# A language-model tower kernel: three-part state input in the token stage, and a reordered start of the expert stage

## The chip, the cores and the metric

The kernel runs on one core of a Trainium2 chip. One core has a matrix engine (TensorE, PE in the profile; PEld are its weight loads), a vector engine (VectorE, DVE), an activation engine (ScalarE, ACT), a general engine (GpSimd, POOL) and an engine that only issues transfers (SyncE, SP), each with its own instruction stream; they meet through semaphores. The metric is the device time of one execution in microseconds, the median of three executions.

## The reference, cut to what matters

The model takes 4 sequences of 512 tokens (2048 tokens, width 256) through an embedding with four state-space layers (the token stage), a second state-space block, a slot-attention block, a gated convolution block and a mixture of 8 experts, each added to the running state `h`. The change touches the token stage and the border between the convolution block and the experts:

```python
def _layer(x, W_in_l, cw, cb, WB, WC, Dv, Wo, g, b):
    x_in, x_gate = split(x @ W_in_l.T)                  # 256 -> 512 + 512
    u = silu(causal_conv4(x_in, cw) + cb)
    Bu = u @ WB.T                                       # 512 -> 64: the state input
    h_t = 0.95 * h_{t-1} + 0.05 * Bu_t                  # scan over the 512 tokens
    y = (hs @ WC.T + Dv * u) * silu(x_gate)             # 64 -> 512
    z = y @ Wo.T + x
    return layernorm(z) * g + b
...
scores = softmax(layernorm(h) @ Wg.T)                   # experts: router over 8
w, idx = top_k(scores, 2); w = w / w.sum()
y = sum over the two chosen experts: w * (W2 (silu(W1 x) * (W3 x)))
```

## The kernel before

**Token stage.** A batch is one sequence of 512 tokens; a layer has four, so there are 16 steps, and a step n works on three or four batches at once, as a pipeline. Each engine runs its own list of work for a step, written out in `pipeline`: the first layer and the drain are unrolled, the other three layers are a loop. TensorE's list in a full step is: turn batch n by transposes (L194); the state output of batch n-2, parts 2 and 3 (`output_of_state`, through `split_product`, L39); the state input of batch n-1 (L205), four products with 64 columns of weights; the output product of batch n-2 (L219), sixteen products; the eight projections of batch n (L39), each of six products; the state output of batch n-1, parts 0 and 1. `split_product` writes an f32 product as three one-pass products of a value's high part (rounded to `F32R`) and low part (what is left). The state input and the output product are plain f32 products.

VectorE makes low parts, the convolution (three instructions at L408 for each part m), the scan (L356), the gate's input `yt` (L330) and the layer norm. ScalarE makes high parts (L260, L250, L267), the first tap `acc` (L297), the silu of the gate (`sg`, L302) and `u` (L283). GpSimd multiplies `yt` by the gate (`yg`, L447) and makes the low part of expert weights (`expert_low`, L460), which has nothing to do with the token stage but is done beside it. `yt` has two buffers: part 3 of `yt` waits until part 1 of `yg` has been read from the other.

The first step of a layer (s = 0) also splits the layer's input weights: ScalarE copies `w_in_high` after it has copied the turned input, and VectorE makes `w_in_low` (L323) after the gate input. TensorE needs both only at the first projection, behind the output product.

**Convolution and expert stages.** The convolution stage also routes the tokens, one batch later: for batch b-1 it makes the normalised rows, the router's logits, the choice (`dve_choose`, L1774 to L1802), the place of each row among its expert's (`pe_ranks`, then `dve_place`, L1808 to L1813), and GpSimd scatters the rows to `expert_rows` in DRAM, 8 indirect transfers for a batch. In the last batch's turn `pe_ranks` and `dve_place` come after all four products with `w_cp` (L1960). The stage ends when all scatters so far have landed; then come the semaphores' clearing and a barrier.

The expert stage starts with the routing of the last batch (the same functions), its scatter, then tables on VectorE (L2302 to L2322), then GpSimd gathers tiles of 128 rows (`s_xt`, L2377), and TensorE runs 39 tiles through the expert weights. SyncE first writes `h` out (L2177, five transfers) and then loads the weights of one expert after another (L2188), two transfers each, where each pair waits for the last one to land.

## Time and profile before

| | us |
|---|---|
| median of 3 executions | 1907.85 (1906.18 to 1908.68) |
| profiled execution | 1904.4, its span 1902.5 |
| token stage, from 0 to | 474.57 |
| second state-space and slot stages, to | 1319.30 |
| convolution stage, to | 1562.18 |
| expert stage, to | 1902.50 |
| a full step of the token stage (296.30 to 322.43) | 26.13 |

The profile's page has for each engine the time in which it was busy, and a chain of waits followed back from the last instruction. The timeline lists instructions in order of time: start, duration, engine, line, operation, output and inputs, the count where equal neighbours are merged, and in brackets how long the engine had been idle before and what ended that. All starts are microseconds from the span's start. Stage borders are read as the first instruction behind a barrier.

### The profile page before, as it was taken

The numbers are of one execution on the slowest core, as the hardware profiler recorded it, in microseconds if no ns is written. First come the engines' busy times: TensorE is split into PE (matmuls) and PEld (weight loads), VectorE is DVE, ScalarE is ACT, GpSimd is POOL, SyncE is SP. The second block draws the span as 40 slices with busy tenths as digits, with TensorE's granted clock in tenths as the row PEclk, the third lists the DMA queues.
The fourth block names the chain that finished last, engine by engine and source line by source line (L and its number), as shares of the span: only waits on it lengthen the run. The fifth ranks groups of instructions, "written<-read, shape, count | busy, mean of one in ns | idle before, by whom it ended". The sixth has DMA issues, their size and how long they took to land. (4 is left out here: it accounts for less than half of the span.)

```text
span 1902.5 us, 24967 instructions
## 1 busy us (share of the span) xinstructions
PE 1544.1 (81%) x8006; PEld 1170.1 (62%) x8006; DVE 1175.2 (62%) x2127; ACT 818.7 (43%) x1353; POOL 700.7 (37%) x578
## 2 busy tenths in 40 slices
PE   5999999995578797696786786575999863999997
PEld 3767676774256575675765552154777543888886
DVE  4788788776389998999996631045445423343433
ACT  4444344440569869679783131012322121232322
POOL 6353435343055755656775200000001122333332
PEclk9999999998779899899899797788999985999999
DMA  5433343331100000000000809912930028664221
GB/s 192 169 121 137 142 148 154 128 123 47 36 1 1 2 1 1 1 1 1 2 1 1 322 1 373 377 54 60 297 91 15 14 81 336 210 222 133 37 38 25
DMA packets 59030, 194.77 MB, mean 102 GB/s; under 512 B 9536, under 2 KB 36544, under 8 KB 41696
## 3 DMA queue, kind: packets, MB, share of 16 engines
q1 hardware_dynamic: 49120, 176.69, 25.4%
q0 software_dynamic: 9792, 16.60, 4.2%
q8 instruction: 63, 1.03, 0.2%
q14 instruction: 55, 0.45, 0.1%
HBM read 128.09 MB, written 65.18 MB: 102 GB/s over the span
## 5 line engine op out<-in xcount | busy, mean ns | idle before, releaser
L936 DVE TENSOR_TENSOR_SCAN s_hs<-s_dA,bank 128x512 f32<-128x512 f32 x256 | 301.4, 1204 | 13.2 <-ACT s_dA L795 8.6
L652 PE MATMUL bank<-ident,s_w 128*128 128x128 f32 x1024 | 173.2, 297 | 46.6 <-DVE s_hs L936 35.4
L663 PE MATMUL bank<-ident,s_hs 128*128 128x128 f32 x1024 | 171.6, 295 | 48.3 <-DVE s_hs L936 27.4
L1047 POOL TENSOR_TENSOR s_w<-s_dtxT,s_bc 128x512 f32<-128x512 f32 x128 | 133.1, 1042 | 154.2 <-PE bank L652 149.4
L663 PEld LDWEIGHTS bank<-ident,s_hs 128*128 128x128 f32 x1024 | 130.2, 152 | 81.1 <-DVE s_hs L936 46.8
L795 ACT ACTIVATE s_dA<-s_dt,s_neg_a 128x512 f32<-128x512 f32 x256 | 172.9, 713 | 8.9 <-DVE s_hs L936 8.9
L39 PE MATMUL bank<-s_w,s_xT 128*128 x702 | 172.1, 390 | 2.6 <-DVE s_hh L2338 1.3
L652 PEld LDWEIGHTS bank<-ident,s_w 128*128 128x128 f32 x1024 | 128.4, 152 | 68.3 <-DVE s_hs L936 41.5
L39 PE MATMUL bank<-xT,w_in_high 128*128 128x512 f32 x512 | 165.3, 398 | 2.9 <-DVE xT L343 2.0
L1056 POOL TENSOR_TENSOR s_y<-s_y,s_part 128x512 f32<-128x512 f32 x120 | 154.4, 1288 | 29.7 <-ACT s_part L807 29.3
L408 DVE SCALAR_TENSOR_TENSOR acc<-bank,taps,acc 128x511 f32<-128x511 f32 (+2 forms) x192 | 143.2, 746 | 25.9 <-ACT acc L297 21.3
L39 PEld LDWEIGHTS bank<-s_w,s_xT 128*128 128x128 f32 x702 | 126.3, 191 | 26.5 <-issue 4.9
L219 PE MATMUL bank<-w_out,yg 128*128 128x256 f32 x512 | 119.9, 394 | 19.5 <-POOL yg L447 19.3
L219 PEld LDWEIGHTS bank<-w_out,yg 128*128 128x128 f32 x512 | 99.7, 197 | 47.2 <-issue 21.5
L447 POOL TENSOR_TENSOR yg<-yt,sg 128x512 f32<-128x512 f32 x64 | 87.4, 1387 | 86.3 <-DVE yt L330 60.1
L39 PEld LDWEIGHTS bank<-xT,w_in_high 128*128 128x128 f32 x512 | 97.1, 190 | 25.3 <-DVE xT L343 2.4
L39 PE MATMUL bank<-s_w,s_hT 128*128 (+1 forms) x702 | 100.5, 291 | 1.9 <-DVE s_hT L2354 1.9
L39 PE MATMUL bank<-xT,w_in_low 128*128 128x512 f32 x256 | 100.4, 392 | 0.0
L814 ACT ACTIVATE s_w<-s_dtxT,s_bc 128x512 f32<-128x512 f32 x128 | 91.5, 717 | 6.1 <-PE bank L652 5.8
L807 ACT ACTIVATE s_part<-bank,s_bc 128x512 f32<-128x512 f32 x120 | 81.5, 679 | 29.0 <-PE bank L663 18.6
L2274 ACT ACTIVATE s_hT<-bank 128x512 fp32r<-128x512 f32 x39 | 23.3, 598 | 163.1 <-PE bank L2227 163.1
L297 ACT ACTIVATE acc<-bank,taps 128x512 f32<-128x512 f32 x64 | 50.0, 780 | 100.5 <-PE bank L39 100.5
(352 smaller groups left out, 2965.0 us busy)
## 6 DMA issues: line engine op xcount, KB each, us to landing
s_w<-expert_parts SPq DMA_DIRECT2D x16, 2176.0 KB, 12.3
s_W<-in_s_W SPq DMA_DIRECT2D x32, 1024.0 KB, 19.7
expert_rows<-s_pad SPq DMA_DIRECT2D x8, 2193.0 KB, 21.9
expert_low<-in_s_w SPq DMA_DIRECT2D x16, 1088.0 KB, 5.0
expert_parts<-expert_high SPq DMA_DIRECT2D x16, 1088.0 KB, 4.0
expert_parts<-expert_low SPq DMA_DIRECT2D x16, 1088.0 KB, 4.0
s_Wg<-in_s_Wg SPq DMA_DIRECT2D x16, 1024.0 KB, 20.8
w_in<-in_W_inT SPq DMA_DIRECT2D x4, 1024.0 KB, 7.1
```

The source lines that it names most:

```text
L39: mm = pe.matmul(out, a, b, start=(start and i == 0), stop=(stop and i == len(terms) - 1))
L219: mm = pe.matmul(bank[PT[j]][:, t * D:(t + 1) * D], yg[:, s % 2, k, (2 * j + t) * P:(2 * j + t + 1) * P], w_out[:, k, :], start=(k == 0), ...
L408: dve.scalar_tensor_tensor(acc[:, m % 2, j:T], pb[:, 0:T - j], taps[:, 4 * m + 3 - j:4 * m + 4 - j], acc[:, m % 2, j:T], ALU.mult, ALU.add ...
L447: pool.tensor_tensor(yg[:, s % 2, m, :], yt[:, m % 2, :], sg[:, s % 2, m, :], ALU.mult).then_inc(yg_ready, 1)
L652: mm = pe.transpose(input_bank(g, c)[:, t * P:(t + 1) * P], w[:, g % 2, t, c * P:(c + 1) * P], ident[:, :])
L663: mm = pe.transpose(state_bank(g, t)[:, c * P:(c + 1) * P], hs[:, g % 2, c, t * P:(t + 1) * P], ident[:, :])
L795: act.activation(dA[:, (g * MI + c) % AHEAD, :], dt[:, b % 2, c, :], ACT.Exp, scale=neg_a[:, c, g % S:g % S + 1]).then_inc(dA_ready, 1)
L807: act.activation(to, state_bank(g, t)[:, :], ACT.Copy, scale=bc[:, b % 2, t, S + s:S + s + 1]).then_inc(part_ready, 1)
L814: act.activation(w[:, g % 2, t, :], dtxT[:, b % 2, t, :], ACT.Copy, scale=bc[:, b % 2, t, g % S:g % S + 1]).then_inc(w_act, 1)
L936: dve.tensor_tensor_scan(hs[:, g % 2, c, :], dA[:, (g * MI + c) % AHEAD, :], input_bank(g, c)[:, :], 0.0, ALU.mult, ALU.add).then_inc(hs_r ...
L1047: pool.tensor_tensor(w[:, g % 2, t, :], dtxT[:, b % 2, t, :], bc[:, b % 2, t, g % S:g % S + 1].broadcast_to([P, INNER]), ALU.mult).then_in ...
L1056: pool.tensor_tensor(y[:, b % 2, t, :], y[:, b % 2, t, :], part[:, t // 2, :], ALU.add).then_inc(part_added, 1)
```

## The change

In the token stage the state input becomes a split product as well. The two parts of the weights stand side by side in `w_b_parts` (64 columns each), so that one product of the high part of `u` fills 128 rows of the result, those of the high weights above and those of the low weights below; the low part of `u` is multiplied by the high weights only. These are eight one-pass products of 512 columns in place of four f32 products. The scan then runs over 128 partitions, two half states, and the state output multiplies them with `w_c` stacked twice. ScalarE computes the high part of `u` by a second silu, GpSimd subtracts to get the low part (`low_u`). The first projection of a step, and its convolution part, move ahead of the output product; in a layer's first step the split of `w_in` moves ahead of the turned input. On GpSimd `expert_low` moves ahead of the variance and waits for the layer norm.

In the convolution stage `h` is written out as batches become ready, `pe_ranks` and `dve_place` of the last turn come after the second `w_cp` product, and the stage no longer waits for the scatters. In the expert stage the weight loads wait for the scatters of the first three batches, and TensorE gets products of `ident` by itself, whose result nothing reads, between the steps of the routing.

```diff
-        w_b = sb("w_b", [P, MI, N])
-        w_c, w_c5, w_c_high, w_c_low = sb("w_c", [N, INNER]), sb("w_c5", [N, INNER]), sb("w_c_high", [N, INNER], F32R), sb("w_c_low", [N, INNER], F32R)
+        w_b, w_b_parts = sb("w_b", [P, MI, N]), sb("w_b_parts", [P, MI, 2 * N], F32R)
+        w_c, w_c_high, w_c_low = sb("w_c", [2 * N, INNER]), sb("w_c_high", [2 * N, INNER], F32R), sb("w_c_low", [2 * N, INNER], F32R)
-        decay = sb("decay", [N, T])
-        xT, u, sg, hs, yg = sb("xT", [P, 2, 2, KD, T], F32R), sb("u", [P, 2, MI, T]), sb("sg", [P, 2, MI, T]), sb("hs", [N, T]), sb("yg", [P, 2, MI, T])
-        hs_parts = sb("hs_parts", [N, 2, 2, T], F32R)
+        decay = sb("decay", [2 * N, T])
...
-                    at(pe, u_ready, MI * n)
+                    at(pe, u_low, MI * n - 1)
                     at(pe, hs_ready, n - 1)
                     if s == 1:
-                        pe.wait_ge(w_b_loaded, l * 16 + 16)
+                        at(pe, w_b_split, l * 2 + 2)
+                    for k in range(MI - 1):
+                        pe.matmul(bank[PB][:, :], w_b_parts[:, k, :], u_parts[:, 0, k, :], start=(k == 0), stop=False)
                     for k in range(MI):
-                        mm = pe.matmul(bank[PB][0:N, :], w_b[:, k, :], u[:, (s + 1) % 2, k, :], start=(k == 0), stop=(k == MI - 1))
-                    mm.then_inc(bu_psum, 1)
+                        if k == MI - 1:
+                            at(pe, u_low, MI * n)
+                        pe.matmul(bank[PB][0:N, :], w_b_parts[:, k, 0:N], u_parts[:, 1, k, :], start=False, stop=False)
+                    pe.matmul(bank[PB][:, :], w_b_parts[:, MI - 1, :], u_parts[:, 0, MI - 1, :], start=False, stop=True).then_inc(bu_psum, 1)
...
+                def project(m):
+                    at(pe, p_conv, n * MI + m - 1)
+                    for k in range(KD):
+                        mm = split_product(pe, bank[PP[m % 2]][:, :], w_parts(k, m * P), x_parts(s, k), k == 0, k == KD - 1)
+                    mm.then_inc(p_psum, 1)
+                    at(pe, g_ready, n * MI + m)
+                    for k in range(KD):
+                        mm = split_product(pe, bank[PG][:, :], w_parts(k, INNER + m * P), x_parts(s, k), k == 0, k == KD - 1)
+                    mm.then_inc(g_psum, 1)
+                if new:
+                    at(pe, xT_ready, n + 1)
+                    if s == 0:
+                        at(pe, w_in_split, l * 2 + 2)
+                    project(0)
                 if old:
                     at(pe, yg_ready, MI * (n - 1))
-                    if new:
-                        at(pe, xT_ready, n + 1)
-                    else:
+                    if not new:
...
+                    for m in range(1, MI):
+                        project(m)
...
-                if isinstance(l, int) and s == 0:
+                if s == 0:
                     split_w_in()
                 at(act, xT_psum, n + 1)
                 at(act, g_psum, n * MI - MI)
                 for k in range(KD):
                     act.activation(xT[:, s % 2, 0, k, :], bank[PT[k]][:, :], ACT.Copy).then_inc(xT_high, 1)
-                if not isinstance(l, int) and s == 0:
-                    split_w_in()
                 if s == 1:
-                    act.wait_ge(w_c_loaded, l * 16 + 16)
+                    act.wait_ge(w_c_loaded, l * 32 + 32)
                     at(act, y_psum, n * MI - MI)
-                    act.activation(w_c5[:, :], w_c[:, :], ACT.Copy, scale=INP).then_inc(w_c_scaled, 1)
-                    at(act, w_c_scaled, l + 1)
-                    act.activation(w_c_high[:, :], w_c5[:, :], ACT.Copy).then_inc(w_c_split, 1)
+                    act.activation(w_c_high[:, :], w_c[:, :], ACT.Copy, scale=INP).then_inc(w_c_split, 1)
...
+                    if m == 0:
+                        at(act, bu_psum, n)
+                    act.activation(u_parts[:, 0, m, :], acc[:, m % 2, :], ACT.Silu).then_inc(u_high, 1)
...
+                if s == 0:
+                    act.wait_ge(w_b_loaded, l * 16 + 16)
+                    at(act, bu_psum, n)
+                    act.activation(w_b_parts[:, :, 0:N], w_b[:, :, :], ACT.Copy).then_inc(w_b_split, 1)
...
+                    if not isinstance(l, int) and s == 0:
+                        split_w_in(l)
...
-                    dve.tensor_tensor_scan(hs[:, :], decay[:, :], bank[PB][0:N, :], 0.0, ALU.mult, ALU.add).then_inc(hs_made, 1)
+                    dve.tensor_tensor_scan(hs[:, :], decay[:, :], bank[PB][:, :], 0.0, ALU.mult, ALU.add).then_inc(hs_made, 1)
...
+                if new:
+                    if s == 0:
+                        at(dve, taps_set, l + 1)
+                    convolve(0)
...
+                        at(dve, w_b_split, l * 2 + 1)
+                        dve.tensor_tensor(w_b_parts[:, :, N:2 * N], w_b[:, :, :], w_b_parts[:, :, 0:N], ALU.subtract).then_inc(w_b_split, 1)
+                    for m in range(1, MI):
+                        convolve(m)
...
+            def low_u(n, s, ms):
+                for m in ms:
+                    at(pool, u_high, n * MI + m + 1)
+                    at(pool, u_ready, n * MI + m + 1)
+                    at(pool, bu_psum, n)
+                    pool.tensor_tensor(u_parts[:, 1, m, :], u[:, s % 2, m, :], u_parts[:, 0, m, :], ALU.subtract).then_inc(u_low, 1)
             def step(l, s, n, new, mid, old, last):
                 if old:
                     gate(n - 2, s, (2, 3))
+                if mid:
+                    if last:
+                        at(pool, x_ready, n - 2)
+                    at(pool, e_high, n)
+                    pool.tensor_tensor(split[:, (s + 1) % 2, :].bitcast(F32R), split[:, (s + 1) % 2, :], high[:, (s + 1) % 2, :], ALU.subtract).then_inc(e_low, 1)
+                if old:
                     at(pool, var, n - 1)
                     at(pool, rstd_ready, n - 2)
                     pool.tensor_tensor(ve[:, s % 2, :], mv[:, s % 2, :, 1], K["eps"][:, 0:TT], ALU.add).then_inc(veps, 1)
                     at(pool, veps, n - 1)
                     at(pool, x_ready, n - 3)
                     pool.tensor_tensor(rstd[:, s % 2, :], ve[:, s % 2, :], K["mhalf"][:, 0:TT], ALU.pow).then_inc(rstd_ready, 1)
+                if new:
+                    low_u(n, s, (0, 1, 2))
                 if mid:
-                    at(pool, e_high, n)
-                    pool.tensor_tensor(split[:, (s + 1) % 2, :].bitcast(F32R), split[:, (s + 1) % 2, :], high[:, (s + 1) % 2, :], ALU.subtract).then_inc(e_low, 1)
                     at(pool, o_psum, 2 * n - 4)
-                    gate(n - 1, s + 1, (0, 1))
+                    gate(n - 1, s + 1, (0,))
+                if new:
+                    low_u(n, s, (3,))
+                if mid:
+                    gate(n - 1, s + 1, (1,))
...
+            for b in range(B - 1):
+                at(sp, h_ready, 2 * b + 2)
+                sp.dma_start(out[b * T:(b + 1) * T, :].rearrange("(t p) d -> p t d", p=P), h[:, b, :, :]).then_inc(route.out_started, 16)
+            sp.dma_start(out[B * T:B * T + P, :], h[:, B, 0, :]).then_inc(route.out_started, 16)
...
-                if b:
-                    route.pe_ranks(pe, b - 1)
+                    if b and m == (MI - 1 if more else 1):
+                        route.pe_ranks(pe, b - 1)
                 if more:
...
+                    if b and not more and m == 1:
+                        route.dve_place(dve, b - 1)
                 if more:
                     gated(b + 1, (2, 3))
-                if b:
...
             route.pool_scatter(pool, B - 2)
-            pool.wait_ge(route.scattered, 16 * 2 * TT * (B - 1))
...
-            for b in range(B):
-                sp.dma_start(out[b * T:(b + 1) * T, :].rearrange("(t p) d -> p t d", p=P), h[:, b, :, :]).then_inc(out_started, 16)
-            sp.dma_start(out[TOK:TOK + P, :], h[:, B, 0, :]).then_inc(out_started, 16)
+            sp.dma_start(out[TOK - T:TOK, :].rearrange("(t p) d -> p t d", p=P), h[:, B - 1, :, :]).then_inc(route.out_started, 16)
+            sp.wait_ge(route.scattered, 16 * 2 * TT * (B - 1))
...
+            def keep_busy(n):
+                for _ in range(n):
+                    pe.matmul(bank[5][:, 0:P], ident[:, :], ident[:, :], start=True, stop=True)
+            keep_busy(12)
             route.pe_turn(pe, B - 1)
+            keep_busy(4)
             route.pe_logits(pe, B - 1)
+            keep_busy(16)
...
+            keep_busy(80)
             pe.wait_ge(table_ready, 3)
...
-            pool.wait_ge(route.scattered, 16 * 2 * TT)
+            pool.wait_ge(route.scattered, 16 * 2 * TT * B)
```

How rows stand now. In the pieces below the first word is the line in its own program; `[waits ...]` names the semaphores. On TensorE in the third step of the first layer, before, from the state input (L205) on:

```order
L205 MATMUL bank<-u,w_b 64x512 [waits hs_ready,u_ready]
L205 MATMUL bank<-u,w_b 64x512 x3
L219 MATMUL bank<-w_out,yg 128x256 [waits w_out_loaded,xT_ready,yg_ready]
L219 MATMUL bank<-w_out,yg 128x256 x15
L39 MATMUL bank<-xT,w_in_high 128x512 [waits p_conv,xT_ready]
L39 MATMUL bank<-xT,w_in_low 128x512
```

The same place now, the state input (L208 to L213) and what follows it:

```order
L208 MATMUL bank<-u_parts,w_b_parts 128x512 [waits hs_ready,u_low]
L208 MATMUL bank<-u_parts,w_b_parts 128x512 x2
L212 MATMUL bank<-u_parts,w_b_parts 64x512 x3
L212 MATMUL bank<-u_parts,w_b_parts 64x512 [waits u_low]
L213 MATMUL bank<-u_parts,w_b_parts 128x512
L39 MATMUL bank<-xT,w_in_high 128x512 [waits p_conv,xT_ready]
L39 MATMUL bank<-xT,w_in_low 128x512
```

The wait for `xT_ready` now stands directly behind the state input, and the output product (L240) comes ten rows of projection later:

```order
L39 MATMUL bank<-xT,w_in_high 128x512 x2
L39 MATMUL bank<-xT,w_in_low 128x512
L39 MATMUL bank<-xT,w_in_high 128x512
L240 MATMUL bank<-w_out,yg 128x256 [waits w_out_loaded,yg_ready]
L240 MATMUL bank<-w_out,yg 128x256 x15
L39 MATMUL bank<-xT,w_in_high 128x512 [waits p_conv]
```

The output product has lost its own wait for `xT_ready`; it has kept the one for `yg_ready`. On GpSimd, before, in the fourth step of the first layer (the first two `yg` of the four belong to the step before):

```order
L447 TENSOR_TENSOR yg<-yt,sg 128x512 x4
L454 TENSOR_TENSOR ve<-mv,eps 128x4
L457 TENSOR_TENSOR rstd<-ve,mhalf 128x4
L460 TENSOR_TENSOR expert_low<-expert_low,expert_high 128x2176
L447 TENSOR_TENSOR yg<-yt,sg 128x512 x2
```

And now (L478 is `low_u`, L470 the gate):

```order
L478 TENSOR_TENSOR u_parts<-u,u_parts 128x512
L470 TENSOR_TENSOR yg<-yt,sg 128x512 x3
L487 TENSOR_TENSOR expert_low<-expert_low,expert_high 128x2176
L491 TENSOR_TENSOR ve<-mv,eps 128x4
L494 TENSOR_TENSOR rstd<-ve,mhalf 128x4
L478 TENSOR_TENSOR u_parts<-u,u_parts 128x512 x3
L470 TENSOR_TENSOR yg<-yt,sg 128x512
```

One `low_u` stands between the two gates of a batch, three stand ahead of them. On TensorE at the end of the convolution stage and the start of the expert stage, before:

```order
L1960 MATMUL bank<-s_f,s_w_cp 128x512 x8
L1718 MATMUL bank<-s_both,s_tri 128x32
L1719 MATMUL bank<-s_before,ones 128x32
L1971 MATMUL bank<-s_w_out,s_r 128x256 x16
L1836 UNCONDITIONAL_BRANCH
L2192 UNCONDITIONAL_BRANCH
L1702 MATMUL bank<-ident,s_rows 128x128 x8
L1711 MATMUL bank<-s_wg,s_xnT 128x8 x8
```

And now:

```order
L2007 MATMUL bank<-s_f,s_w_cp 128x512 x4
L1760 MATMUL bank<-s_both,s_tri 128x32
L1761 MATMUL bank<-s_before,ones 128x32
L2007 MATMUL bank<-s_f,s_w_cp 128x512 x4
L2018 MATMUL bank<-s_w_out,s_r 128x256 x16
L1878 UNCONDITIONAL_BRANCH
L2239 UNCONDITIONAL_BRANCH
L2244 MATMUL bank<-ident 128x128 x12
L1744 MATMUL bank<-ident,s_rows 128x128 x8
L2244 MATMUL bank<-ident 128x128 x4
L1753 MATMUL bank<-s_wg,s_xnT 128x8 x8
L2244 MATMUL bank<-ident 128x128 x16
```

The two rank products (L1760, L1761) have moved two `w_cp` products up; 12, 4 and 16 products of `ident` stand around the turn and the logits, and 80 more behind the last ranks.

## Rows read from the trace of the kernel before

**Rows 1.** Windows: us, busy of PE, PEld, DVE, ACT, POOL, granted clock, DMA.
```profile
1562.18:1603.93 41.75, 8.32 (x34) 7.00 (x35) 17.46 (x95) 5.60 (x8) 13.83 (x15) 0.50 0.89 323
296.30:322.43 26.13, 25.86 (x110) 18.93 (x109) 20.90 (x40) 11.33 (x16) 11.14 (x7) 1.00 0.44 173
331.39:337.00 5.61, 5.61 (x18) 4.66 (x19) 3.87 (x10) 2.54 (x2) 0.00 (x0) 0.70 0.39 160
```

**Rows 2.** Timeline of one full step, and the next step's start.
```profile
295.31 0.62 ACT L283 ACTIVATE u<-acc 128x512 f32<-128x512 f32 x1
297.32 2.55 POOL L447 TENSOR_TENSOR yg<-yt,sg 128x512 f32<-128x512 f32 x2 [4.62 <-DVE yt L330]
298.90 3.65 PE L205 MATMUL bank<-u,w_b 128*64 128x512 f32 x8
302.82 7.17 PE L219 MATMUL bank<-w_out,yg 128*128 128x256 f32 x32 [0.27 <-POOL yg L447]
309.63 0.58 PE L39 MATMUL bank<-xT,w_in_high 128*128 128x512 f32 x1
313.91 4.90 POOL L460 TENSOR_TENSOR expert_low<-expert_low,expert_high 128x2176 fp32r<-128x2176 f32 x1
320.84 0.49 PE L39 MATMUL bank<-hs_parts,w_c_high 64*128 64x512 f32 x1
```

**Rows 3.** Timeline of the third layer change, step 322.43 to 352.67.
```profile
322.75 0.63 ACT L283 ACTIVATE u<-acc 128x512 f32<-128x512 f32 x1 [0.69 <-DVE acc L408]
324.62 1.92 ACT L260 ACTIVATE w_in_high<-w_in 128x2048 fp32r<-128x2048 f32 x1
324.70 1.27 DVE L343 TENSOR_TENSOR xT<-bank,xT 128x512 fp32r<-128x512 f32 x2
326.71 4.56 POOL L447 TENSOR_TENSOR yg<-yt,sg 128x512 f32<-128x512 f32 x2 [0.71 <-DVE yt L330]
327.21 2.93 DVE L323 TENSOR_TENSOR w_in_low<-w_in,w_in_high 128x2048 fp32r<-128x2048 f32 x1
331.39 8.86 PE L219 MATMUL bank<-w_out,yg 128*128 128x256 f32 x32 [2.72 <-POOL yg L447]
351.09 0.49 PE L39 MATMUL bank<-hs_parts,w_c_high 64*128 64x512 f32 x1
```

**Rows 4.** Timeline of the token stage's drain and the barrier.
```profile
448.40 4.78 POOL L460 TENSOR_TENSOR expert_low<-expert_low,expert_high 128x2176 fp32r<-128x2176 f32 x1
458.33 9.05 PE L219 MATMUL bank<-w_out,yg 128*128 128x256 f32 x32 [8.28 <-POOL yg L447]
474.57 1.40 DVE L486 BATCH_NORM_STATS2 s2n_st<-h 128x6 f32<-128x256 f32 x4 [1.15 <-PEq L2419]
```

**Rows 5.** Timeline of the end of the convolution stage.
```profile
1539.44 1.41 DVE L2101 SCALAR_TENSOR_TENSOR s_r<-bank,s_par,s_r 128x512 f32<-128x512 f32 x2
1547.60 0.96 POOL L1828 DMA_INDIRECT expert_rows<-s_rows,s_slots  x1 [19.64 <-DVE s_slots L1813]
1553.70 0.69 DVE L2109 TENSOR_TENSOR h<-bank,h 128x512 f32<-128x512 f32 x1 [2.76 <-PE bank L1971]
```

**Rows 6.** Timeline: logits in the convolution stage, then the start of the expert stage.
```profile
1531.81 1.85 PE L1711 MATMUL bank<-s_wg,s_xnT 128*128 128x8 f32 x16
...
1566.87 1.97 PE L1702 MATMUL bank<-ident,s_rows 128*128 128x128 f32 x8 [13.21 <-DVE s_rows L1761]
1570.01 3.58 PE L1711 MATMUL bank<-s_wg,s_xnT 128*128 128x8 f32 x16 [1.17 <-ACT s_xnT L1726]
1580.32 1.04 POOL L1828 DMA_INDIRECT expert_rows<-s_rows,s_slots  x1 [14.93 <-DVE s_slots L1813]
1597.54 1.00 POOL L2377 DMA_INDIRECT s_xt<-expert_rows,s_xrow  x1 [7.31 <-DMA expert_rows<-s_rows,s_slots]
1603.93 6.42 PE L39 MATMUL bank<-s_w,s_xT 128*128 x18 [1.13 <-DVE s_xT L2347]
```

**Rows 7.** The tile `expert_rows`, 1540 to 1560: issue to landing of its transfers.
```profile
DMA to landing us min/median/max: 2.4/2.5/2.7
```

68 lines of the change are left out of this document (30 added, 38 removed).

## The prediction, made before the changed kernel was run

> **What bounds the kernel now.** I read the busy times by window first, then the timeline of a full step, of a layer change, of the drain, and of the way from the convolution stage into the experts. In a full step of the token stage TensorE is busy for 25.86 of 26.13 us at a granted clock of 1.00, VectorE for 20.90, ScalarE for 11.33 and GpSimd for 11.14 [rows 1]; its one wait on another engine's result to be seen in the rows is 0.27, for `yg` [rows 2]. So there TensorE's own work is the time, and what is taken from it counts in full, until another engine is late. At a layer change it is not: TensorE waits 2.72 us for `yg`, and then runs 5.61 us at 0.70 of the clock [rows 1, 3]. In the drain it waits 8.28 us for `yg`, which stands behind `expert_low` on GpSimd [rows 4]. At the end of the convolution stage GpSimd has waited 19.64 for the slots when it starts the third batch's scatter [rows 5]. From 1562.18 to 1603.93 TensorE is busy for 8.32 of 41.75 us, at 0.50 (1.2 GHz): this stretch is a chain through routing, scatter and gather [rows 1, 6].
>
> **A full step.** P is the time when the projections are done and the state output begins: 320.84 for the step shown, and 320.84 - 26.13 = 294.71 for the one before [rows 1, 2]. Between 309.63 and 320.84 run 48 one-pass products: 11.21 / 48 = 0.234 us each [rows 2]. The eight of the new state input therefore take 1.87 in place of 3.65, 1.78 less. If nothing else is late, the state input starts at P + 4.19 (298.90) as now and ends at P + 6.06, the first projection (12 products, 2.80) ends at P + 8.86, the output product takes 309.63 - 302.82 = 6.81, and the other 36 projection products 8.41: a step of 24.08, 2.05 less.
>
> What is late next is `yg`, which the output product needs. On GpSimd there now stand, in a row, `low_u` 2, `yg` 0, `low_u` 3, `yg` 1, then `yg` 2 and 3 of the batch ahead. `low_u` 2 needs the second silu of part 2: the first starts at 295.31, P + 0.60, each is 0.62 [rows 2], so P + 1.84. A `yg` is 2.55 / 2 = 1.27 [rows 2]. A `low_u` is not in the trace. It reads and writes as many elements as a `yg`; `expert_low`, a subtraction of the same kind, took 4.90 for 2176 columns [rows 2], 1.15 for 512. The other end is a `yg` beside VectorE's `w_in_low`, 4.56 / 2 = 2.28 [rows 3]. I take 1.27. Six of these are 7.6, and with 0.2 for the two hand-overs, my allowance, the last `yg` is there at P + 9.7, where TensorE could start at P + 8.86. The output product then starts at P + 9.7, and the step is 9.7 + 6.81 + 8.41 = 24.9: 1.2 less, not 2.05. GpSimd carries four more operations, 11.14 + 5.1 = 16.2 of 24.9, but they come at the wrong moment. `yt` 3 waits for `yg` 1, and so later than before, and the scan stands behind it on VectorE; by its busy time (20.90 of 24.9) VectorE can still keep up, with 4.0 to spare. ScalarE has four more silus, 2.5, in a step where it was busy for 11.33: its list for one part (0.62 twice, the first tap, the gate's silu) is about as long as the 2.7 that TensorE needs for a part. I cost it at nothing; if its cover were gone, it would be some 0.2 a step. Scan, high and low of the state on 128 partitions in place of 64 cost nothing, as their length is the 512 columns.
>
> There are 16 steps: the first two have no output product ahead, three (n = 4, 8, 12) are layer changes, and 11 are full ones. 11 x 1.2 = 13.2 less. I leave the start at nothing (a microsecond either way): GpSimd now does four `low_u` before the first state input, which itself is shorter.
>
> **A layer change.** Before, the output product started at 331.39, P + 10.55, and the step took 351.09 - 320.84 = 30.25, of which 8.86 - 7.17 = 1.7 are the lower clock [rows 2, 3]. Now the split is ahead: ScalarE's last two silus end at P + 1.91 + 0.63 + 0.62 = P + 3.2, `w_in_high` (1.92) at 5.1, `w_in_low` (2.93) at 8.0, the low part of the turned input (1.27) at 9.3, with the small copy of the taps rather at 10 [rows 3]. The projection can run from there to P + 12.8; `yt` 2, 3 and then the last `yg` end at about P + 13.2. From P + 13.2 the step needs 15.2, that is 28.4, against 28.6 before at equal clock. So the reordering pays for itself with the first projection and no more: nothing for the three. TensorE still waits about 3 us, so that the lower clock may come or stay away: 1.7 either way for each.
>
> At this place the trace and a rule part. The two `yg` beside `w_in_low` took 4.56, and `w_in_low` itself 2.93 [rows 3]: GpSimd was the one slowed. The Trainium skill (SBUF — State Buffer, section "SBUF: two separate sides") says that VectorE with two SBUF inputs and GpSimd take the shared port pair as an exclusive lock, and that the loser blocks for the other's whole instruction. By it `w_in_low` could also be the loser, behind a `low_u` or `yg`; that is 1.27 for each of three layer changes, 3.8 in the sum. I stay with the row.
>
> **The drain.** `expert_low` (4.78) no longer stands ahead of the gate [rows 4], but the output product ahead of it starts 9.7 - 8.1 = 1.6 later, as in a full step (302.82 is P + 8.1 [rows 2]). 4.8 - 1.6 = 3.2 less. Token stage: 13.2 + 3.2 = 16.4 less.
>
> **Into the experts.** The last `dve_place` now follows the two `r2` operations that end at 1539.44 + 1.41 = 1540.85, and lasts a microsecond; its scatters start near 1542, not at 1547.60 [rows 5], and end their issue near 1552 (8 in 9.9, since the issue of the last batch's runs from 1580.32 to 1597.54 - 7.31 = 1590.23 [rows 6]). With no wait for their landing the stage ends with VectorE's `h`, 1553.70 + 0.69 = 1554.39, plus the barrier, 1.15 at the end of the token stage [rows 4, 5]: 1555.5 in place of 1562.18, 6.6 less. The place operations lie between products that VectorE waits for, and cost nothing.
>
> In the expert stage the filling products keep TensorE at full clock, if they do what they are there for. The turn then takes half of 1.97, and the logits 1.85, as in the convolution stage, in place of 3.58 [rows 6]: 1.0 + 1.7 = 2.7 less. An f32 product of 256 columns is 6.81 / 16 = 0.43 [rows 2], so one of `ident` with 128 is 0.21. The first 12 take 2.6 and lie in 1566.87 - 1562.18 = 4.7; the 4 take 0.9 and lie in 1.17; the 16 take 3.4 and lie in the 6.7 from the logits' end, 1573.59, to the first scatter [rows 6]. The 80 take 17 and end before the first gathered rows are there. So the scatter starts 18.14 - 2.7 = 15.4 after the stage's start, 9.3 earlier than before in all. What comes behind it I take as it was: the gather starts 7.31 after the last scatter's issue, when the weight transfers filled the queues [rows 6]; a scatter with the queues free landed in 2.5 [rows 7], so the bounds are 4.8 less and, with the weights now starting earlier, some 4 more. The first up product (18 products) falls from 6.42 to 18 x 0.234 = 4.2, 2.2 less [rows 2, 6]. Head: 9.3 + 2.2 = 11.5 less. The 39 tiles and the end stay.
>
> **The sum.** 16.4 + 11.5 = 27.9 less. The sum is against the profiled execution, 1904.4, which gives 1876.5; that execution is 3.45 under the median of 1907.85, and from the median it is 1880. That is the predicted time.
>
> **The rivals.**
> - TensorE stays the bound, because GpSimd's low parts are quicker (1.15 or less) and the gates hide: 11 x 2.05 + 4.8 - 0.8 = 26.6 in the token stage, 38 in all, 1870. For it: the chain misses TensorE's time by only 0.8. Against: six operations in a row with nothing to spare.
> - The clock falls in the full steps too. TensorE now waits 0.8 in each; after a wait of 2.72 the rows show 0.70 and 1.7 lost [rows 1, 3]; after one of 0.27 they show 1.00 [rows 1, 2]. 11 x 1.7 = 18.7 back: 1899.
> - The head gives only its earlier start, since the scatters and the gather wait for weight transfers either way, or the clock is low again when the gathered rows come: 6.6 in place of 11.5, 1885.
> - Slower: GpSimd's six operations collide with VectorE's in each step as they do with `w_in_low`, at 2.28 each. The chain grows by 6 x 1.0 = 6, 11 x 6 = 66, for 1946. It decides from 1.7 an operation on (27.9 / 11 = 2.5 a step). Against: only the convolution, `yt` and the turned input lie beside them, which lay beside `yg` before at 1.27.
> - The change does nothing measurable: the savings are eaten by a slower VectorE list behind the late `yt` 3, about 2.5 a step; 1907.
>
> **How the numbers follow.** My forecast has 0.52, the full TensorE gain 0.13, the lower clock 0.14, the smaller head 0.14, the slower case 0.04, no change 0.03. The forecast's own bounds (the landing, 1.7 for each layer change, 1.15 to 1.5 for a `low_u`) give 1868 to 1890; the lower clock in part of the steps takes it to 1894, the full gain to 1866. 1866 to 1894 holds 8 in 10. A measurement of this kernel tells 0.2% (3.8 us) from no change. Faster by more than that: 0.52 + 0.13 + 0.14 + 0.14 = 0.93; within: 0.03; slower: 0.04.
>
> **What the profile would show.** Right: full steps of 24.9, an idle of about 0.8 before the output product with `yg` as its releaser, `low_u` near 1.27; layer changes of 28 to 30; a drain without the wait of 8.28; the expert stage's start some 23 us earlier than before (16.4 + 6.6), a granted clock near 1.00 from there, and 15 from the start to the first scatter. Wrong: steps of 24.1 (no wait) or 26 and more (VectorE or ScalarE named as releaser), a granted clock below 1.00 in full steps, filling products that run on when the rows have come, or a gather more than 10 behind the last scatter.

## The result, and where the time went

| | before | after |
|---|---|---|
| median of five runs, us | 1907.85 (1906.18 to 1913.74) | 1898.23 (1893.89 to 1903.10) |
| ratio | | 0.9939, 95% interval 0.9916 to 0.9961 |
| profiled execution, us | 1904.4 | 1893.89 |
| its span, us | 1902.5 | 1892.1 |
| mean granted clock | 0.916 | 0.921 |

The change gains 9.6 us where 27.9 were forecast, and 1898.23 lies outside the range of 1866 to 1894. Repeated beside the later experiments, the changed kernel measured 1896.7 against 1910.58 (0.9931, 0.9905 to 0.9957).

Both spans are cut at the same marks: the third step's first transpose, the first instruction behind the barriers that end the token stage and the convolution stage, and the first up product. Each row is the difference of a length, after minus before.

| stretch | forecast | measured |
|---|---|---|
| start, up to the third step | 0 | +13.4 (54.73 to 68.10) |
| ten full steps | -12.0 | -13.0 |
| three layer changes | 0 | +1.6 |
| last step and drain | -4.4 | -4.6 |
| stages between, code unchanged | 0 | -3.7 (844.8 to 841.1) |
| convolution stage | -6.6 | -6.9 (242.8 to 235.9) |
| expert stage up to the first up product | -2.7 | +2.3 (41.75 to 44.04) |
| from there to the end | -2.2 | +0.6 |
| sum | -27.9 | -10.4 |

Two rows carry the miss: the start and the head of the expert stage. What was forecast in detail came out close.

The timeline of a full step of the changed kernel, to be read beside [rows 2] (columns: start, duration, engine, line, operation and tiles, idle before and its releaser):

```profile
303.55 1.27 POOL L478 TENSOR_TENSOR u_parts<-u,u_parts 128x512 fp32r<-128x512 f32 x1 [1.43 <-ACT u_parts L294]
304.69 0.50 PE L39 MATMUL bank<-hs_parts,w_c_high 128*128 128x512 f32 x1 [0.65 <-DVE yt L346]
304.78 1.30 POOL L470 TENSOR_TENSOR yg<-yt,sg 128x512 f32<-128x512 f32 x1
306.05 1.28 POOL L478 TENSOR_TENSOR u_parts<-u,u_parts 128x512 fp32r<-128x512 f32 x1
306.19 0.84 PE L208 MATMUL bank<-u_parts,w_b_parts 128*128 128x512 f32 x3
306.87 1.09 PE L212 MATMUL bank<-u_parts,w_b_parts 128*64 128x512 f32 x4
307.30 3.82 POOL L470 TENSOR_TENSOR yg<-yt,sg 128x512 f32<-128x512 f32 x3
311.18 7.17 PE L240 MATMUL bank<-w_out,yg 128*128 128x256 f32 x32 [0.28 <-POOL yg L470]
```

The low part of u takes the 1.27 that was estimated, and GpSimd runs six operations without a gap until the output product can start. TensorE also waits 0.65 earlier in the step, for VectorE's `yt`. The windows of this step, of the last layer change and of the expert stage's head (busy time of each engine, then granted clock, DMA share and GB/s):

```profile
303.00:327.74 24.74, 23.82 (x109) 19.37 (x108) 21.28 (x40) 13.06 (x21) 16.39 (x11) 1.00 0.48 188
327.74:357.41 29.67, 25.14 (x109) 20.26 (x108) 25.36 (x43) 15.16 (x23) 18.61 (x11) 0.94 0.32 123
1548.92:1592.96 44.04, 32.01 (x258) 30.71 (x259) 17.44 (x95) 5.59 (x8) 13.82 (x15) 0.88 0.84 323
```

A step is 24.74, against 24.9 forecast and 26.13 before, still at full clock. In the last line TensorE is busy for 32.01 us where it was busy for 8.32 [rows 1], at 0.88 instead of 0.50; and yet the stretch has grown from 41.75 to 44.04.

**The start.** VectorE and GpSimd in the changed kernel:

```profile
26.71 7.07 POOL L462 TENSOR_TENSOR h<-h,positions 128x1024 f32<-128x1024 f32 x3
27.23 8.05 DVE L430 TENSOR_TENSOR w_b_parts<-w_b,w_b_parts 128x256 fp32r<-128x256 f32 x1
33.74 1.25 POOL L478 TENSOR_TENSOR u_parts<-u,u_parts 128x512 fp32r<-128x512 f32 x1
35.20 4.53 DVE L400 SCALAR_TENSOR_TENSOR acc<-bank,taps,acc 128x511 f32<-128x511 f32 x6
47.15 4.85 POOL L487 TENSOR_TENSOR expert_low<-expert_low,expert_high 128x2176 fp32r<-128x2176 f32 x1
47.36 4.66 DVE L367 COPY d_vec<-par 128x4 f32<-128x4 f32 x1
51.94 1.21 DVE L372 TENSOR_TENSOR_SCAN hs<-decay,bank 128x512 f32<-128x512 f32 x1
```

A subtraction of 256 columns takes 8.05 us. It starts 0.5 behind GpSimd's additions and ends, at 35.28, 0.3 after GpSimd's run of four operations. A copy of four columns takes 4.66, beside `expert_low`. All of the convolution's later work, and then the scan, stand behind them on VectorE. Before, there was no such subtraction, and `expert_low` lay earlier:

```profile
27.02 7.15 POOL L439 TENSOR_TENSOR h<-h,positions 128x1024 f32<-128x1024 f32 x3
34.11 4.81 POOL L460 TENSOR_TENSOR expert_low<-expert_low,expert_high 128x2176 fp32r<-128x2176 f32 x1
38.62 0.34 DVE L351 COPY d_vec<-par 128x4 f32<-128x4 f32 x1
```

**The last layer change** after:

```profile
329.51 1.31 POOL L470 TENSOR_TENSOR yg<-yt,sg 128x512 f32<-128x512 f32 x1
331.74 2.49 DVE L339 TENSOR_TENSOR w_in_low<-w_in,w_in_high 128x2048 fp32r<-128x2048 f32 x1 [1.71 <-ACT w_in_high L271]
332.02 3.32 POOL L470 TENSOR_TENSOR yg<-yt,sg 128x512 f32<-128x512 f32 x1
334.15 1.23 DVE L357 COPY taps<-par 128x20 f32 x1
335.30 1.27 DVE L361 TENSOR_TENSOR xT<-bank,xT 128x512 fp32r<-128x512 f32 x2
336.81 0.76 PE L39 MATMUL bank<-xT,w_in_high 128*128 128x512 f32 x1 [3.88 <-DVE xT L361]
```

The `yg` issued 0.28 after `w_in_low` ends at 335.34, which is 1.27 (its own time) behind 334.07: it lay still until `w_in_low` was nearly over. The copy of the taps, issued at 334.15, ends at 335.38 with that `yg`: 1.23 for a copy that took 0.17 at the start of the program.

**The head of the expert stage.** TensorE (fillers are the products with `ident` alone; each leaves two records), then GpSimd:

```profile
1555.88 1.95 PE L1753 MATMUL bank<-s_wg,s_xnT 128*128 128x8 f32 x16 [0.28 <-ACT s_xnT L1768]
1563.56 18.11 PE L2244 MATMUL bank<-ident 128*128 128x128 f32 x160
1589.49 0.66 PE L2259 MATMUL bank<-ident,s_xt 128*128 128x128 f32 x2 [7.82 <-DMA s_xt<-expert_rows,s_xrow]
1592.96 6.91 PE L39 MATMUL bank<-s_w,s_xT 128*128 x18 [1.13 <-DVE s_xT L2403]
...
1564.87 1.04 POOL L1870 DMA_INDIRECT expert_rows<-s_rows,s_slots  x1 [12.74 <-DVE s_slots L1855]
1582.86 0.99 POOL L2433 DMA_INDIRECT s_xt<-expert_rows,s_xrow  x1 [8.08 <-DMA expert_rows<-s_rows,s_slots]
```

The scatter starts 15.95 after the stage's start (18.14 before, 15.4 forecast). But the gather waits 8.08 for its landing (7.31 before), the gathered rows come 6.6 later, the fillers have been over for 7.8 by then, and the up product takes 6.91, not 4.2.

### The profile page after: what moved, and what is told of

Its sections match the earlier page's. It is cut to its first block and busy times, and to the rows that moved or that the text cites. A ratio compares the mean times of both kernels' runs of the same rounds, so it can differ in the third digit from the quotient of the medians.

```text
span 1892.1 us, 25654 instructions
## 1 busy us (share of the span) xinstructions
PE 1543.6 (82%) x8230; PEld 1206.6 (64%) x8230; DVE 1194.9 (63%) x2131; ACT 845.1 (45%) x1417; POOL 786.6 (42%) x642
## 5 line engine op out<-in xcount | busy, mean ns | idle before, releaser
L39 PE MATMUL bank<-xT,w_in_high 128*128 128x512 f32 x512 | 176.2, 416 | 22.8 <-DVE xT L361 13.7
L39 PEld LDWEIGHTS bank<-xT,w_in_high 128*128 128x128 f32 x512 | 102.3, 200 | 48.4 <-issue 12.9
L240 PE MATMUL bank<-w_out,yg 128*128 128x256 f32 x512 | 116.1, 386 | 10.5 <-POOL yg L470 10.5
L240 PEld LDWEIGHTS bank<-w_out,yg 128*128 128x128 f32 x512 | 97.7, 193 | 29.3 <-POOL yg L470 13.7
L478 POOL TENSOR_TENSOR u_parts<-u,u_parts 128x512 fp32r<-128x512 f32 x64 | 82.5, 1289 | 69.4 <-ACT u_parts L294 69.4
L39 PE MATMUL bank<-xT,w_in_low 128*128 128x512 f32 x256 | 104.8, 409 | 0.0
L487 POOL TENSOR_TENSOR expert_low<-expert_low,expert_high 128x2176 fp32r<-128x2176 f32 x16 | 83.0, 5187 | 47.0 <-DVE h L385 47.0
L2444 POOL DMA_INDIRECT out_h<-s_yt,s_xt x39 | 61.9, 1587 | 93.0 <-DVE s_yt L2399 89.9
```

Of the source, the lines that this page charges most:

```text
L39: mm = pe.matmul(out, a, b, start=(start and i == 0), stop=(stop and i == len(terms) - 1))
L240: mm = pe.matmul(bank[PT[j]][:, t * D:(t + 1) * D], yg[:, s % 2, k, (2 * j + t) * P:(2 * j + t + 1) * P], w_out[:, k, :], start=(k == 0), ...
L478: pool.tensor_tensor(u_parts[:, 1, m, :], u[:, s % 2, m, :], u_parts[:, 0, m, :], ALU.subtract).then_inc(u_low, 1)
L487: pool.tensor_tensor(split[:, (s + 1) % 2, :].bitcast(F32R), split[:, (s + 1) % 2, :], high[:, (s + 1) % 2, :], ALU.subtract).then_inc(e_l ...
```

## Experiments

Each was timed beside the kernel before on its chip; the ratio is to that.

**The parts alone.** The token stage of the changed kernel in the kernel before, and the changed kernel with the token stage of before.

> The token stage as changed, all other stages as before. The theory from the two traces (blocking at the start): the changed token stage ends 2.6 us earlier, since full steps save 1.4 each and the first two steps lose 13.4. So this kernel is 1 to 5 us under the one before (about 1904), the second step's transposes again start near 68 (before: 54.7) and the subtraction for the low weights of w_b takes about 8 us. The rival, that the token stage alone saves what was forecast (16) and something outside it eats the gain, expects about 1892.

Measured: 1904.41, ratio 0.9963 (0.9945 to 0.9981). The third step starts at 66.69 with the subtraction at 8.07 and the copy at 4.63; the token stage ends at 473.38.

> The token stage as before, the convolution and expert stages as changed. Theory: the convolution stage ends 6.6 to 6.9 us earlier, and the expert stage itself is 2 to 3 us longer than before (340.3), because the gather meets the third expert's weight load and the first up product runs at a low clock: 4 us under the kernel before, about 1904. The rival, that the head alone gives the forecast 11.5, expects 1896 and an expert stage of 335 to 336.

Measured: 1901.99, ratio 0.995 (0.9937 to 0.9963). The expert stage takes 341.9, 1.6 more than before, and its up product starts at 42.83. The two parts save 0.37% and 0.50%, the whole 0.61%, and 0.69% when repeated: they add up within their intervals, so nothing points to an interaction of the two.

**The subtraction of w_b and the copy of D, moved.**

```diff
             split_w_in(0)
+            split_w_b(0)
+            dve.tensor_copy(d_vec[:, :], of_layer(0, slice(5 * MI, 6 * MI))).then_inc(d_set, 1)   # second run only
             embed_first()
```

> The changed kernel, but in the first layer ScalarE and VectorE split w_b right behind w_in, ahead of the first batch, when GpSimd only issues gathers. If VectorE's subtraction (two inputs in SBUF) was blocked by GpSimd's additions of the positions (8.05 us where the amount of work is 0.4), it now takes below 1 us, the second convolution part starts near 28.5 and not at 35.2, and the token stage ends 6 to 9 us earlier than in the changed kernel. If the start was late because GpSimd itself got to the low parts of u late, whatever VectorE does, it ends less than 2 us earlier. The copy of d_vec (4.66 us) may stay blocked behind expert_low or fall away with the shift.

Measured: 1889.66, ratio 0.9889 (0.9872 to 0.9906). ScalarE's copy of the high part has moved ahead too. The third step starts at 58.38, 9.7 earlier, and the token stage ends at 461.09, 10.9 earlier, more than the 6 to 9 expected. VectorE:

```profile
13.10 0.42 DVE L347 TENSOR_TENSOR w_b_parts<-w_b,w_b_parts 128x256 fp32r<-128x256 f32 x1
39.09 4.48 DVE L375 COPY d_vec<-par 128x4 f32<-128x4 f32 x1
```

The same subtraction takes 0.42 at a moment when GpSimd only issues transfers. The copy, unmoved, is now early and is held by `expert_low` all the same.

> The one before (w_b split early) and the first layer's copy of d_vec moved there too. Blocking theory: neither VectorE instruction is longer than 1 us, the scan of the first state input starts about 2 us behind it, and of the 13.4 us lost in the first two steps 10 to 12 come back: the token stage ends near 460, the kernel is 20 to 22 us under the one before (1886 to 1888). The rival (GpSimd late by its own work: four low parts and the additions) expects at most 3 of the 13.4 back.

Measured: 1887.17, ratio 0.9857 (0.9835 to 0.9879). The copy takes 0.17 and the third step starts at 54.44, at the 54.73 of the kernel before: the whole 13.4 is back. The token stage ends only 10.0 earlier. Of the 3.7 in between, 1.9 are in the last step and the drain, whose first output product took 8.86 where it took 7.17; 0.8 are in the first layer change (30.77, at a granted clock of 0.89 where it was 0.94) and 0.8 in the step behind the last one (25.56 against 24.74).

**Who holds whom.** The changed kernel with nothing moved on VectorE, but a wait on GpSimd:

```diff
             pool.wait_ge(pos_loaded, 16)
+            at(pool, w_b_split, 2)
             for b in range(1, B):
```

> The changed kernel with one wait added on GpSimd: ahead of its three long adds at the start (7.1 us) it waits until VectorE has made the lower part of w_b. Nothing moves on VectorE. Theory A (VectorE's subtraction is held only because GpSimd's adds start a moment before it, as in six profiles of this order against one where it started first and took 0.42 us): the subtraction takes 0.42 us, GpSimd's adds start behind it near 27.5 us, the third step starts near 59 us instead of 68.1 and the copy of D still takes 4.5 to 5 us beside GpSimd's expert_low; the end comes 8 to 10 us earlier than the changed kernel's. Theory B (w_b itself or something else at this place is late): the subtraction stays long, or the wait moves the whole start, and the third step still starts after 66 us.

Measured: 1886.98, ratio 0.9872 (0.9847 to 0.9897), 9.7 under the changed kernel on the same chip. VectorE and GpSimd:

```profile
27.25 0.41 DVE L430 TENSOR_TENSOR w_b_parts<-w_b,w_b_parts 128x256 fp32r<-128x256 f32 x1
27.82 7.15 POOL L463 TENSOR_TENSOR h<-h,positions 128x1024 f32<-128x1024 f32 x3 [1.09 <-issue]
39.06 0.83 DVE L367 COPY d_vec<-par 128x4 f32<-128x4 f32 x1
```

The subtraction starts at the same time as ever and takes 0.41, so its inputs were not late: what made it long was that GpSimd's run had begun before it. Here the copy of D also got ahead of `expert_low` (39.83), which was not expected, and the third step starts at 55.95.

> The changed kernel once more, on the chip and beside the runs of the others: if the subtraction of w_b is decided by which engine comes first, some 6 of 7 executions have the 8 us hold, the median stays 8 to 12 us over the run in which GpSimd waits, and an execution without the hold is some 9 us shorter. The up product of the expert stage should again start 44 us after the stage's start.

Measured: 1896.7, ratio 0.9931 (0.9905 to 0.9957); subtraction 8.13, copy 4.54, third step 67.04, up product 44.44 after the stage's start. All six times lie between 1889 and 1904, so I cannot tell an execution without the hold by its time alone. Of nine profiles with this order, eight have it (6.92 to 8.13); the ninth is the run without fillers and with held weights, below, where VectorE came first by 0.7:

```profile
26.30 0.42 DVE L430 TENSOR_TENSOR w_b_parts<-w_b,w_b_parts 128x256 fp32r<-128x256 f32 x1
27.03 7.15 POOL L462 TENSOR_TENSOR h<-h,positions 128x1024 f32<-128x1024 f32 x3
```

There the token stage ends at 461.36, without any edit to it; the seven others without an edit to it end it at 471.05 to 475.14, and four profiles of the old token stage at 474.36 to 476.81. Which engine comes first, by half a microsecond, went with some ten at the end of the stage. Each of these kernels has one profile, so it is not shown that one and the same kernel can have both orders; the run in which GpSimd waits is what shows the cause.

**The taps at a layer change.** VectorE's copy of the taps ahead of its wait for `w_in_high`.

> The changed kernel, but at the three layer changes VectorE copies the convolution's coefficients (1.23 us, ahead of the first tile's transposed copy) before it waits for the lower part of w_in, not behind it. Theory A (the copy stands on the chain that ends at TensorE's wait of 3.88 us for xT): the transposed tile comes 1.0 to 1.3 us earlier at each of three layer changes, the token stage is 3 to 4 us shorter, near 468.5 us at its end instead of 471.94. Theory B (the copy is done beside the wait for another thing, GpSimd's yg above all, so the wait only changes its name): the token stage's end moves by less than 1 us.

Measured: 1891.01, ratio 0.9907 (0.9877 to 0.9936). TensorE's wait for the turned input is 2.76 in place of 3.88, and the three changes take 28.88, 28.81 and 27.66 in place of 29.98, 31.05 and 29.67; 1.1 of each is the copy, and at the last one the window's granted clock rose from 0.94 to 1.00 as well. Of these 5.4 us the last step and the drain gave 3.2 back at a low clock (its output product 10.20 in place of 7.17). The token stage ends at 468.35, 3.6 earlier, 1.6 of it before the third step, which this edit does not touch. The theory of the copy holds; the sum over the stage is not a measure of it.

**The fillers.** 80 fillers behind the logits made 116, then all of them removed.

> The changed kernel with 116 instead of 80 filler products behind the logits, so that they last 8.1 us longer (36 at 0.226 us) and end near the first gathered rows, 40 us after the stage's start, instead of 7.8 us ahead of them. Theory A (the up product is slow because the clock fell in that gap): it takes 3.5 to 4.5 us instead of 6.9, and the end comes 2 to 3 us earlier. Theory B (something else, such as the weights still arriving, slows it): it stays above 6 us and the end stays within 1 us, or moves by what the fillers delay.

Measured: 1896.73, ratio 0.9928 (0.9901 to 0.9955). The up product takes 6.68 and starts 44.94 after the stage's start. That is a time of theory B, yet by the windows below it is the clock of theory A that makes it long. The fillers lasted until the rows came (wait 0.18), and TensorE ran the first transposes at full clock, but after them it had two gaps (1.79 for the second tile's rows, 1.33 for VectorE) and was granted 0.61 and then 0.53:

```profile
1594.00:1598.00 4.00, 2.31 (x19) 1.91 (x18) 0.42 (x1) 0.38 (x1) 0.95 (x1) 1.00 1.02 418
1598.00:1602.00 4.00, 2.39 (x7) 1.77 (x8) 0.42 (x1) 0.38 (x1) 0.00 (x0) 0.61 1.01 418
1602.00:1606.00 4.00, 4.00 (x12) 3.23 (x11) 0.00 (x0) 0.43 (x1) 0.00 (x0) 0.53 0.32 83
```

> The changed kernel without any of the filler products on TensorE (12, 4, 16 and 80 of them) that keep it busy in the head of the expert stage. Theory A (the fillers pay only for the products of the head, turn and logits, and have run out by the up product): turn and logits take 2 to 4 us more, the last scatter starts some 2 us later, as in the kernel before (18.1 us after the stage's start instead of 16.0), the up product stays at its 6.9 us, and the end comes 1 to 3 us later. Theory B (the fillers themselves delay the products behind them, and what the head gains is taken back by the transfers anyway): the end moves by less than 1 us, or comes earlier. Read from the stage's start in the profile; in the whole time the fillers are then worth under 0.2%.

Measured: 1896.7, ratio 0.9931 (0.9908 to 0.9953). The gather starts 33.88 after the stage's start (33.94 with all fillers), the up product 44.27 (44.04). The scatter that the fillers make 2.2 earlier lands at the same moment, GpSimd's wait for it being 5.82 instead of 8.08. The stage takes 343.4, against 343.2.

**The weights held.** SyncE's queue holds the second expert's weights (2.2 MB in each of two transfers) until the scatters and the first four gathers have landed:

```diff
                 need(sp, w_loaded, 32 * e)
+                if e == 1:
+                    sp.wait_ge(route.scattered, 16 * 2 * TT * B)
+                    for u in range(XR - 1):
+                        sp.wait_ge(x_gathered[u], 16)
```

> The changed kernel, but the queue of SyncE waits, ahead of the second expert's weights, until all scatters and the first four gathers have landed. Theory A (the scatter's and the gathers' transfers are slow because the weights of the experts after the first move at the same time): the last scatter is waited for by some 2.5 us instead of 8.08, the first gather's rows land some 3 us after it instead of 6.6, so TensorE gets the rows some 9 us earlier, at 32 us after the stage's start instead of 40.6, and finds its clock at full speed; the end comes 7 to 9 us earlier, near 1889 us, if the second expert's weights are still in time. Theory B (the transfers are slow by themselves, or a held queue only moves the collision): the waits stay within 1.5 us of the changed kernel's, and the time stays within 2 us of it or grows by the wait for the second expert's weights.

Measured: 1890.65, ratio 0.9914 (0.9887 to 0.9941). The DMA views of the two kernels over the same stretch (last number: median us from issue to landing), the changed kernel first:

```profile
expert_rows<-s_rows,s_slots POOLq DMA_INDIRECT x8, 7.2
s_xt<-expert_rows,s_xrow POOLq DMA_INDIRECT x8, 6.3
```

and with the weights held:

```profile
expert_rows<-s_rows,s_slots POOLq DMA_INDIRECT x8, 2.5
s_xt<-expert_rows,s_xrow POOLq DMA_INDIRECT x9, 2.8
```

The timeline of the latter:

```profile
1576.54 0.99 POOL L2437 DMA_INDIRECT s_xt<-expert_rows,s_xrow  x1 [2.61 <-DMA expert_rows<-s_rows,s_slots]
1583.86 5.66 PE L39 MATMUL bank<-s_w,s_xT 128*128 x18 [1.38 <-DVE s_xT L2407]
```

The up product starts 35.78 after the stage's start, 8.3 earlier, and the stage takes 335.8, 7.4 less, though its rows now had to wait for the last fillers. Its 5.66 are at a granted clock of 0.70.

> The changed kernel, with the second expert's weights held only until the scatters have landed, not the gathers. It parts the two collisions. If each is its own: the scatters land after 2.5 us, the gathers now start together with 2.2 MB of weights and land after 5 to 7 us, so that the first up product starts 38 to 40 us after the stage's start (44.0 with nothing held, 35.8 with both held). Rival: the first gathers, issued within 4 us, get through before the weights fill the queues, land after 3 us, and the up product starts at 36 to 37 us; then holding for the scatters is all that is needed.

Measured: 1890.2, ratio 0.9897 (0.9872 to 0.9921). Scatters land in 2.6, gathers in 6.7 again; the up product starts at 38.56. In the start of the up product 5.5 us came back with the scatter and 2.8 with the gathers.

> The kernel before, with one addition: the queue of SyncE holds the second expert's weights until the last scatters and the first four gathers have landed. It tells what the reworked head is worth when its transfers are not slowed. Theory A (the head's gain of 2.2 us up to the scatter, and the earlier up product, were eaten by the collision of transfers with weights): the last scatter lands after some 2.6 us instead of 7.31, and the expert stage takes 338 to 340 us, 2 to 4 us more than the 335.8 us of the reworked head with held weights; the whole comes 3 to 6 us earlier than before. Theory B (the old head profits as much, so the head's rework is worth nothing in the expert stage either way): the stage takes within 1 us of 335.8.

Measured: 1903.73, ratio 0.9968 (0.9947 to 0.9989). The old head with held weights: the up product starts at 36.84 and the stage takes 335.6. The reworked head with held weights took 335.8. So here theory B: with 80 fillers the rework brings the expert stage nothing that these two profiles show; its worth is the convolution stage's end.

> The changed kernel with held weights as in the run with that edit alone, and without filler products. With weights not held the fillers were worth nothing, since the scatter and the gathers landed at the same moment with and without them. Theory A (the transfers absorbed what the fillers gain): with held weights the gain arrives, so without fillers the last scatter starts 18.0 us after the stage's start instead of 16.0, the gathered rows reach TensorE 1 to 2 us later than 32.6 us, and the expert stage takes 336.5 to 338 us instead of 335.8. Theory B (fillers are worth nothing even there, as they also hold up the first rows until they end): within 0.5 us of 335.8, or under it.

Measured: 1893.38, ratio 0.9913 (0.988 to 0.9946). The gather starts at 30.50 (28.46 with fillers), the up product at 36.85 (35.78), the stage takes 336.5 (335.8): at the lower edge of theory A. The earlier issue now arrives at the up product, 1.1 us of it. Whether the stage gains is not settled: the old head, also without fillers, started its up product at 36.84 and took 335.6, so one profile each does not resolve 0.7 us.

> The kernel before once more, for a second profile of its expert stage. In the first the gathered rows landed after 2.9 us and the up product started 41.75 us after the stage's start; in the run with the same head behind the changed token stage it started at 44.46. If the first profile caught a lucky gap between two experts' weights, this one starts it at 44 to 45 us; if the old head is really better placed, at 41.5 to 42.5.

Measured: 1908.44, ratio 0.9986 (0.9972 to 1.0001). In this second profile of the kernel before, the up product starts at 43.33, with a wait of 3.19 for the second tile's rows. With the old head three profiles now stand at 41.75, 43.33 and 44.46; with the new one at 42.73 to 44.94 over nine, one of them with 116 fillers. The first was the luckiest of the three.

**Together.** All three moves on VectorE; then with the held weights and 74 fillers too.

> The changed kernel with three moves on VectorE in the token stage: the lower part of w_b and the copy of the D coefficients at the start, ahead of GpSimd's long adds, and the copy of the convolution's coefficients at the layer changes ahead of the wait for w_in. If the three are independent, their gains add up: 13.0 us (third step starts at 54.4 instead of 68.1) and three times 1.1 us, so the token stage ends near 456 to 459 us instead of 471.94, and the median lies near 1883 us. If the later move only takes idle time that the earlier ones already took, the end stays near 461.9.

Measured: 1879.64, ratio 0.9855 (0.9825 to 0.9885). The third step starts at 55.39 and the token stage ends at 455.42, where the kernel before has 474.57: 19.2 less, more than the 16.4 that the forecast gave to the change itself.

> The three moves of the token stage together with the held weights and 74 instead of 80 filler products behind the logits (they ended 1.4 us after the first rows had landed in the run with held weights). If token stage and expert stage are independent, the gains add: 13 to 16 us and 7.4 to 8.4 us off the changed kernel's 1898.2 us, so 1874 to 1878 us, about 0.983 of the kernel before. If the chip's clock takes part of it back, 1878 to 1884.

Measured: 1874.82, ratio 0.9813 (0.9782 to 0.9843): the fastest of all. Its first products:

```profile
1571.01 0.41 PE L2272 MATMUL bank<-ident,s_xt 128*128 128x128 f32 x2
1572.45 0.41 PE L2272 MATMUL bank<-ident,s_xt 128*128 128x128 f32 x2 [1.02 <-DVE s_xT L2416]
1574.24 4.12 PE L39 MATMUL bank<-s_w,s_xT 128*128 x18 [1.38 <-DVE s_xT L2416]
1633.31 0.69 PE L2272 MATMUL bank<-ident,s_xt 128*128 128x128 f32 x2 [5.38 <-DMA s_xt<-expert_rows,s_xrow]
```

The up product starts at 34.64 and takes the 4.12 that was forecast (4.2). In the last line TensorE waits 5.38 for a later gather. It lies beside a load of weights issued at 1617.14, and the hold may have moved the one onto the other, but this is not shown: the three other profiles with the same hold have no such wait. The profiled execution (1880.92) is the slowest of the five; whether the others have it is not known.

## Why the prediction was wrong

**The start at nothing: wrong, 13.4 us, the largest cause.** The step that failed is the sentence "I leave the start at nothing (a microsecond either way)". It counted GpSimd's added operations and left out what the change adds to VectorE there: a subtraction with both inputs in SBUF, beside 7.1 us of GpSimd's additions, which took 8.05 instead of 0.42, and a copy that now meets `expert_low`, 4.66 instead of 0.34. Moving or guarding the two brings the third step back to 54.4 to 56.0. In the token stage everything else came to -16.0, against -16.4 forecast; the profile in which VectorE won the race shows that stage 13.2 shorter than before, its copy of D still held for 5.08.

**The rule that I set aside: it was right, and so was the row that I held against it.** "GpSimd was the one slowed" was a misreading of [rows 3], which fit the rule to 0.1 us. Read by it, GpSimd's first `yg` runs from 326.71 for 1.27, to 327.98. `w_in_low`, issued at 327.21, waits for that, then needs its own 2.2 (2.29 at the start of the program, with nothing beside it) and ends at 330.14. The second `yg` starts then and ends 1.27 later, at 331.4, where the row has 331.27. So no engine need have been slower: they took turns, and both rows are long because each holds a wait. The timelines above show the same with 8.05, 4.66, 3.32 and 1.23, and the run in which GpSimd waits shows it from the other side. The Trainium skill (SBUF — State Buffer, section "SBUF: two separate sides") says that VectorE, in a two-port mode or with two SBUF inputs, and GpSimd hold the shared port pair as an exclusive lock, whoever starts first keeping it for the whole instruction. The traces agree, down to `xT`, which reads one input from PSUM and keeps 0.67 to 0.69 a tile. The price that the prediction gave the rule, 1.27 for each `w_in_low`, did not come as such: `w_in_low` took 2.49, 0.3 over its own 2.2, and 1.1 fell on the copy of the taps behind it. I applied the rule to the one place that I had a row for, and not to each VectorE operation that the change adds; the subtraction at the start was the one that mattered. In one point the rows go beyond it: the 8.05 us span four GpSimd operations in a row, not one.

**The full steps: right in the chain that bounds them.** Nine of the ten took 24.73 to 24.83 and the first 25.23, against 24.9; a low part of u 1.27 to 1.29; clock 1.00 in all ten. The output product starts 9.5 behind P (301.64 here), against 9.7, with the last `yg`. The idle of 0.8 was there too, but not where it was forecast: 0.24 to 0.38 stand before the output product, and mostly 0.64 earlier, where TensorE waits for VectorE's `yt`. That wait was not in the prediction, which gave VectorE 4.0 to spare; it costs little, as the output product waits for GpSimd's six operations all the same. The rival of the full TensorE gain was out. So was that of the lower clock, though its 1899 is nearly the measured time: that is chance.

**The layer changes: near, by other terms.** Forecast 28.4 at full clock and 28 to 30 in the profile, with "TensorE still waits about 3"; measured 29.98, 31.05 and 29.67 with waits of 3.88 to 3.90, at granted clocks of 0.94, 0.89 and 0.94. The copy of the taps, priced at under a microsecond, stood 1.23 in the chain, 1.1 of it behind a `yg`.

**The drain and the convolution stage's end: right in size** (4.6 and 6.9, against 4.4 and 6.6). In the drain the wait of 8.28 for `yg` became 4.20, not nothing, and the output product ahead of it now waits 2.93 where it had no such wait; that one was forecast as a start 1.6 later.

**The head of the expert stage: wrong, 7.8 us.** The step was "What comes behind it I take as it was". The fillers did bring the scatter forward, by 2.2. But its landing is set by the weights in the queues, not by its issue: with or without fillers the gather starts 33.9 after the stage's start. The prediction had this as its rival of the smaller head (1885), at 0.14, and both of its numbers were in the rows: a wait of 7.31 beside the weights, 2.5 with the queues free [rows 6, 7]. The second term, the up product at 4.2, needed the full clock when the rows came. The prediction itself has the 80 fillers end before the rows, and [rows 1, 3] have a wait of 2.72 with 0.70 behind it, but it gave this no price; they ended 7.8 us too early. 116 did not help: behind them TensorE had gaps of 1.79 and 1.33, and was granted 0.61 and 0.53. Gaps of 1.02 and 1.38 behind fillers were followed by 0.70 in one run (5.66 for the up product) and by 1.00 in another (4.12), so the length of the gaps alone does not decide it, and what does stays open. And the 41.75 on which it stood was a good draw: the other two profiles of the same head have 1.6 and 2.7 more. That part of the error was in the choice of one execution as the measure of a stretch whose end is a race between transfers.

Beside the collision the Trainium skill (DMA: Bandwidth & Descriptors, section "SWDGE vs HWDGE vs iDMA") says that transfers issued by GpSimd and by SyncE feed different queues inside each DMA engine, between which the engine takes turns. Landings of 2.5 alone and 7.2 beside the weights agree with a small transfer that waits for its turn; the runs do not show the turns themselves.

**What no run settled.** The stages between, of unchanged code, took 3.7 us less here; over the profiles they take 841.1 to 847.3. And the granted clock in the drain differs from execution to execution (its first output product took 7.17, 8.86 or 10.20), which gave back part of what two of the edits gained. I can only say that it does, not what decides it.
